# A decoder's last stage: the gates' rank behind the third set of maxima, the logits behind that set's scores

### What is the reference?

```python
qkv = (x @ W_qkv + b_qkv).reshape(B, S, 3, H, hd)      # S=256, H=16, hd=8
q, k, v = (qkv[:, :, 0], qkv[:, :, 1], qkv[:, :, 2])
attn = softmax(jnp.einsum('bqhd,bkhd->bhqk', q, k) / sqrt(hd), axis=-1)
attn_out = jnp.einsum('bhqk,bkhd->bqhd', attn, v).reshape(B, S, D)
gate = softmax(x @ W_gate + b_gate, axis=-1)           # E = 8 experts
top_g, top_i = jax.lax.top_k(gate, 2)
combine = jnp.sum(jax.nn.one_hot(top_i, E) * top_g[..., None], axis=2)
expert_out = jnp.einsum('bsd,edf->bsef', x, W_experts) + b_experts
out = layernorm(x + attn_out + jnp.einsum('bsef,bse->bsf', expert_out, combine))
```

### Which lines change?

It moves two things and changes no instruction. On TensorE the scores of the third set (`first_maxima(now, 2)`) come before the 32 matmuls of the logits instead of behind them. On VectorE the rank of the gates comes behind the two reductions of the third set (`maxima` 4 and 5) instead of before them. ScalarE's order stays.

```diff
                 pe.wait_ge(*S["m_k_kept"].at(now, 1))
                 keys(now, 1, 2)
                 first_maxima(now, 1)
+                first_maxima(now, 2)
                 pe.wait_ge(*S["xT_kept"].at(now, 5 * ITEMS + 4))
                 for it in items:
                     for t in tiles:
                         mm = pe.matmul(PS[:, 0, at:at + EXPERTS], ...
                 mm.then_inc(*S["logits"].up(now))
-                first_maxima(now, 2)
                 queries(now, 2, 3)
...
                 maxima(now, 2)
                 maxima(now, 3)
-                ranks(now, 1, 0, 0, ITEMS, PS[:, 0:1, 0:ITEMS * TILES * EXPERTS], K("m_bg"), m_wide)
                 maxima(now, 4)
                 maxima(now, 5)
+                ranks(now, 1, 0, 0, ITEMS, PS[:, 0:1, 0:ITEMS * TILES * EXPERTS], K("m_bg"), m_wide)
                 keep_keys(now, 2, 1)
```

### Where does the old version spend its time?

The page is one execution under the profiler, slowest core; times in us unless marked ns, Lnnn a source line. Parts: engine busy times, 40 slices in busy tenths (PEclk is TensorE's granted clock), DMA queues, the critical chain, the costliest instruction groups (busy, mean ns, idle before and its releaser), DMA issues.

```text
span 1548.3 us, 31068 instructions
## 1 busy us (share of the span) xinstructions
PE 1334.1 (86%) x12432; PEld 963.0 (62%) x12432; DVE 1219.3 (79%) x2497; ACT 926.9 (60%) x1855; POOL 299.3 (19%) x261
## 2 busy tenths in 40 slices
PE   4687899999988888989967879999999798789886
PEld 2566777777766754544445667777777586444443
DVE  1886999999975867777678779999998758667775
ACT  3565677777754655554473657777777456375443
POOL 0012354232431010000001025341423210100000
PEclk9797999999998989999998879999999998899999
DMA  9910111011100000000010001111101000000001
GB/s 304 283 47 18 42 50 42 29 43 31 29 25 1 11 1 1 2 1 2 1 28 1 1 23 54 39 42 34 43 25 29 18 1 1 1 1 2 1 2 28
DMA packets 79070, 51.71 MB, mean 33 GB/s; under 512 B 5968, under 2 KB 76521, under 8 KB 78672
## 3 DMA queue, kind: packets, MB, share of 16 engines
q1 hardware_dynamic: 74832, 41.62, 9.1%
q0 software_dynamic: 4096, 8.11, 1.9%
HBM read 19.00 MB, written 31.00 MB: 32 GB/s over the span
## 4 chain that ended last, share of the span: by engine, by line
PE 65%; DVE 26%; ACT 5%; issue 3%; SPq 1%; DMA 0%; DVEq 0%; ACTq 0%
PE PS L1196 8%; PE PS L880 7%; DVE arena L2145 5%; DVE xs L2315 5%; PE PS L1238 4%; PE PS L823 3%; PE PS L839 3%; PE PS L867 3%; PE PS L665 2%; PE PS L888 2%; PE PS L505 2%; PE PS L919 2%; DVE xs L1776 2%; PE PS L831 2%; PE PS L896 2%
## 5 line engine op out<-in xcount | busy, mean ns | idle before, releaser
L1697 ACT ACTIVATE arena<-PS 128x512 f32<-128x512 f32 x256 | 138.2, 593 | 144.7 <-PE PS L1196 144.7
L2315 DVE TENSOR_REDUCE xs<-PS 128x4 f32<-128x1024 f32 x128 | 156.0, 1224 | 62.2 <-PE PS L1185 62.2
L1196 PE MATMUL PS<-arena 32*128 32x256 f32 x1024 | 142.7, 398 | 27.4 <-DVE xs L2315 25.5
L1185 PE MATMUL PS<-arena 32*128 32x256 f32 x1024 | 139.7, 408 | 7.5 <-DVE xs L2315 4.6
L1196 PEld LDWEIGHTS PS<-arena 32*128 32x128 f32 x1024 | 91.0, 184 | 87.0 <-issue 82.3
L2483 POOL TENSOR_SCALAR arena<-arena 128x512 f32<-128x512 f32 x56 | 83.2, 1487 | 310.4 <-ACT arena L1517 310.4
L880 PE MATMUL PS<-arena 128*128 128x128 f32 (+1 forms) x1024 | 127.9, 278 | 16.7 <-DVE arena L2145 16.7
L880 PEld LDWEIGHTS PS<-arena 128*128 128x128 f32 x1024 | 119.1, 191 | 28.6 <-DVE arena L2145 28.4
L1521 ACT ACTIVATE arena<-arena 128x512 f32<-128x512 f32 x64 | 40.3, 630 | 108.9 <-POOL arena L2483 89.9
L2145 DVE TENSOR_TENSOR arena<-PS,consts 128x1024 f32<-128x1024 f32 x64 | 78.3, 1224 | 32.8 <-PE PS L867 32.8
L1185 PEld LDWEIGHTS PS<-arena 32*128 32x128 f32 x1024 | 84.6, 188 | 13.2 <-issue 9.3
(11 more groups left out here) (270 smaller groups left out, 3490.3 us busy)
## 6 DMA issues: line engine op xcount, KB each, us to landing
sent<-zero SPq DMA_DIRECT2D x8, 1024.0 KB, 10.3
made<-zero SPq DMA_DIRECT2D x8, 1024.0 KB, 10.2
made<-arena SPq DMA_DIRECT2D x60, 128.0 KB, 1.8
arena<-sent SPq DMA_DIRECT2D x52, 128.0 KB, 2.1
weights<-w_pack SPq DMA_DIRECT2D x1, 3592.0 KB, 11.5
x_in<-x SPq DMA_DIRECT2D x8, 256.0 KB, 5.8
out<-xs SPq DMA_DIRECT2D x8, 256.0 KB, 2.4
consts<-const_pack SPq DMA_DIRECT2D x1, 1125.0 KB, 12.8
```

The costliest lines, as they stand in the source:

```text
L1185: mm = pe.matmul(max_banks(2 * m + part)[:, h % 2, t * T:(t + 1) * T], lhsT=m_Q[j][lanes, q, at:at + P], rhs=m_K[j][lanes, q, b * T:(b + 1 ...
L1196: mm = pe.matmul(PS[:, h, k * T:(k + 1) * T], lhsT=m_K[j][lanes, q, at:at + P], rhs=m_Q[j][lanes, q, b * T:(b + 1) * T], start=True, stop= ...
L1697: act.activation(m_P[i % 2][:, 4 * (g % 2) + h].rearrange("p k t -> p (k t)"), PS[:, h, :], ACT.Exp, scale=float(SD) ** -0.5).then_inc(*S[ ...
L2315: v.tensor_reduce(mx.rearrange("p t h -> p h t"), max_banks(s).rearrange("p h (t k) -> p h t k", k=T), AX.X, ALU.max, negate=True).then_in ...
```

### What were the times without the change?

| what | value |
|---|---|
| time, three runs | 1547.72 us median (1545.0 to 1547.78) |
| profiled execution | 1550.07 us, span 1548.3 us |
| TensorE (PE) busy | 1334.1 us, 86% |
| VectorE (DVE) busy | 1219.3 us, 79% |
| ScalarE (ACT) busy | 926.9 us, 60% |
| chain that ended last | PE 65%, DVE 26%, ACT 5%, issue 3% |
| PE clock by slices | 0.7 to 0.9 or more of full speed |

### What did the forecast say?

TensorE's order up to the first values, released to ScalarE's in-order queue, was taken as the path. 1.1 us per opening, 2.3 us for two, plus 0.5 us for an earlier half clock gave 1550.5 us, range 1546.5 to 1557.0.

### Did it help?

The edit hardly moved the run time (+0.48%).

The changed kernel took 1553.88 us median (1551.85 to 1559.11, six runs), the kernel before 1547.26 us (1545.0 to 1547.78, six runs): ratio 1.0048, 95% interval 1.0033 to 1.0064. It is slower by about half a per cent, some 7 us. Its profiled execution took 1553.61 us, with a span of 1551.8 us.

A forecast was written before the change was run, and what follows sets the result against it.

The forecast's parts named there:

- the third scores would wait for their banks: Last stage's opening, TensorE: third set's scores wait until 581.73, idling TensorE about 2.5 us; they end near 583.0.
- their maxima would then run under the logits: VectorE in the opening: third set's maxima (2.35 us) run to 585.4, under logits ending near 587.2 instead of 583.4.
- the rank would end later: VectorE in the opening: the rank, 4.9 us, ends near 592.1 instead of 588.3.
- TensorE's order up to the first values sets the end through ScalarE's queue: End of the opening: ScalarE's in-order queue copies first values at 594.85, released by TensorE; values forecast 1.1 us later.
- The sum: Opening to first values: slow stretch shifted 3.7 us, values end near 596.0, 1.1 us later; twice that is 2.3 us.
- up to 4 us more in each round: Logits: the idle 2.5 us may bring half clock before them, costing up to 4 us each round; 0.5 us added.
- The rival, the order itself: Opening, theory B of the experiments: later logits and rank cost by themselves; the prediction gives it no chance.
- The other side, faster: Scores before the logits keep the clock up; each opening ends 0.8 us earlier, 1546.1 us; faster by over 0.2%: 0.08.

### Why was the prediction right in direction and too small in size?

**The cause.** The change made TensorE idle for 2.53 us ahead of the third set's scores, which have to wait until VectorE has read their banks. The half clock (granted 0.50, 1.2 GHz) then came at the front of the logits or already within the third set's scores, instead of in the last microsecond of the logits, and the 32 small matmuls, with everything waiting for them, took 6.26 and 7.00 us instead of 4.17 and 4.21. A second fall of the clock behind the experts' first bias, where the loop of heads begins, cost another 1.6 and 1.5 us. The stage, from its first maxima to its last product with the values, grew from 195.3 and 195.4 us by 4.1 us in the first round and 5.5 in the second; the time rose by 0.48%. With unread matmuls in the idle stretches of TensorE's opening and the new order kept, the ratio to the kernel before was 0.9994 (0.9984 to 1.0004), the clock over the logits was 0.82 and 0.85 again, and the stage was 196.8 us in both rounds, of which 0.65 us was an extra matmul itself. It is not the luck of one execution: in the three kernels that kept the 2.53 us of idle time the logits took 6.20 to 7.00 us in all six profiled rounds, in the five that did not have it 3.74 to 4.46 us in all ten.

**Direction and order of events: right.** The forecast was 1550.5 us, 2.8 us up, within 1546.5 to 1557.0; 1553.88 us lies inside. The outcome called likeliest, no change beyond 0.2% (chance 0.50), missed: 0.48% is slower by over 0.2%, which had 0.42. It was forecast that the third scores would wait for their banks about 2.5 us (2.53 measured), that their maxima would then run under the logits (they did), that the rank would end later (by 3.8 us; counted from the first maxima it was 5.8 in the first round, as the logits were slow), and that TensorE's order up to the first values sets the end through ScalarE's queue. That copy started 19.2 us behind the first maxima before and 21.7 us after, in the first round.

**The step that failed: where the half clock falls.** The sum took the slow stretch as fixed to the logits: it would begin behind them as before and just move along, giving 1.1 us per round and 2.3 us in all. That is what the clock did in the run with the idle stretches filled (granted 0.82 over the logits, 0.51 behind them), and there the sum nearly held: without the extra matmul on the chain, each opening was 0.8 us longer, through the fourth set's scores at half clock, against 1.1 forecast. With the idle stretch it fell at the front of the logits in the first round and already within the third set's scores in the second (1.67 us instead of 1.15), and the way to the first bias grew by 2.5 and 4.0 us. The prediction named this, "up to 4 us more in each round", but weighed it at 0.5 us for both rounds together. It measured 2.1 and 2.8 us in the logits alone. The rows held a warning: in the kernel before, the clock had fallen some 3 us into the logits (0.55 from 582.30 to 583.30), with TensorE counted as busy all the time. So nothing tied the fall to the end of the logits, and nothing showed that it would stay there behind a new idle stretch.

**A term that was missing: the second fall.** Behind the first bias the clock fell again for about 3.4 us in both rounds. The bias itself waits for ScalarE 2.2 us, as it did before with no such fall. With matmuls in this idle stretch the fall was gone and the way from the first bias to the last product was 170.7 and 170.6 us instead of 172.4 and 172.3, against 170.8 before. But the idle stretch ahead of the bias is not the whole cause: with only the stretch ahead of the third set's scores filled, the second fall was gone in the first round as well (170.8 us, granted 1.00). Why the idle stretch ahead of the bias is harmless in the kernel before isn't shown; what stands ahead of it differs.

**The rival, the order itself.** That the later rank costs by making VectorE's chain longer looked right for a while: with the rank alone moved, and the logits as fast as before, the stage took 198.8 and 198.7 us. But TensorE idled there 1.51 and 1.10 us in a row, with 1.2 us of work between, and ran at 0.50 from the second of them on. With unread matmuls put there and the same order, the clock behind the rank stayed at 1.00, the stage took 193.8 and 195.2 us, and the whole kernel 0.9986 of the time before (0.9977 to 0.9994). The order of the logits alone, on the other hand, is costly: with the rank left in front, the kernel took 1570.24 us, 1.0144 of the time before, since VectorE idled 7.46 us for logits with the third maxima undone and TensorE then 3.81 us for VectorE.

**The other side, faster.** It was named as the strongest way to a gain that the third set's scores, put between the idle stretch and the logits, keep the clock up. Their 1.15 us did not. More work in that place did: with 3.70 us of matmuls there, the logits took 4.04 and 3.74 us.

**How the size stands to the measured time.** In the profiled pair the two stages are 9.6 us longer and the spans differ by 3.5 us, because the rest of the program went 6 us faster, part of it ahead of any changed instruction, where the clock was low for 6.8 us and not for 10.2. The medians differ by 6.6 us. How much of the 9.6 us is typical is only known through the ratios. That the time stayed inside the forecast range owes something to its width and to this scatter: the full 9.6 us on top of 1547.7 would have been 1557.3 us, just outside.

The Trainium skill, page "TensorE: Matmul & The Clock Gate", section "HAM oscillation — how this bites in real kernels", says that waits for DMA between short bursts of matmuls drop TensorE to its lower clock, so that the next burst begins slow. The trace agrees in part: behind 2.53 us of waiting the clock did fall, but not at once. The third set's scores still ran at full clock in the first round (1.15 us), and the logits behind them were granted 0.56 and 0.50. For matmuls with few rows the same section advises to restructure the loop so that TensorE stays at the higher clock. The run with the idle stretches filled bears out that aim, by another means: the clock over the logits was 0.82 and 0.85, and the loss was gone.

### What carries over to other kernels?

Before an order is changed so that TensorE waits a few microseconds, look at the granted clock of what follows the wait, and price that work at half clock too (the 32 matmuls of the logits took 3.74 us at 1.00 and 7.00 us at 0.50), above all when the clock already falls within it. A later rank, reduction or copy on another engine can look like the cause while it only makes TensorE idle; filling the idle stretch with unread matmuls, and leaving the order alone, helps to tell the two apart. What such matmuls cost where they stand on the chain has to be taken off, and the unchanged kernel with the same filling would be the control that is missing here. Where executions scatter by as much as the effect, measure the stage between two of its own rows, and use the ratio of many runs for the whole.

### What did the runs show of the hardware that was not expected?

- TensorE can be counted as busy without a gap and lose the clock: in the kernel before, 32 matmuls of eight columns filled 4.10 us out of 4.10 and the grant was 0.88 in them and 0.50 behind.
- Two short idle stretches, 1.51 and 1.10 us with 1.2 us of small matmuls between them, were followed by a fall to 0.50 that went on for some 13 us, to about 605, though TensorE was busy 7.65 us of the last 7.70. In the kernel before, idle stretches of 1.69, 0.94 and 2.33 us with more work between them passed without a fall.
- Where the clock falls can move without any change to TensorE's work up to that point: with only VectorE's rank moved, the logits took 3.74 us in the first round instead of 4.17.
- Unread matmuls can make a kernel faster: with the rank alone moved, four of them per round took it from 1.0038 of the time before to 0.9986.
